# Weights loaded in six halves, later modulations moved into the first step, and three reorderings in a DiT block kernel

## The edit

The prologue loads Q, K and V weights as six halves, each with its own semaphore and its own split, ahead of x of turn 1, the MLP modulation weights and the gate weights. Those last two are staged in buffers that are free until the end of step 0 (before: in parts of `qk`), and their products move from the prologue to behind the second scores of step 0. The first shift of `h1` moves from GpSimd to VectorE. In the loop, V's third product (`values(2)`) is cut in two, and its first half runs before the second scores; one more 32-row part of the second tile's transposes goes before `att_low`. In the last step some VectorE and ScalarE operations change places. The number of split, projection and attention products is the same.

```diff
-        PARTS = [(wqkv_hi[:, :, n:n + HALF], wqkv_lo[:, :, n:n + HALF], stage_q[:, :, n:n + HALF], stage_in[0], 16)
-                 for n in range(0, INNER, HALF)]
-        PARTS += [(wqkv_hi[:, :, n * INNER:(n + 1) * INNER], wqkv_lo[:, :, n * INNER:(n + 1) * INNER], stage, stage_in[n], 16)
-                  for n, stage in ((1, stage_k), (2, stage_v))]
-        Q_PARTS, K_PARTS, V_PARTS = 2, 3, 4
+        PARTS = []
+        for section, stage in enumerate((stage_q, stage_k, stage_v)):
+            for n in range(0, INNER, HALF):
+                cols = slice(section * INNER + n, section * INNER + n + HALF)
+                PARTS.append((wqkv_hi[:, :, cols], wqkv_lo[:, :, cols], stage[:, :, n:n + HALF], stage_in[len(PARTS)], 16))
+        V_PARTS = len(PARTS)
 
...
             load_x(0, Turn(1, 0))
+            sp.dma_start(wmod1, wmod_v[:, :, 0, 0:2, :].rearrange("p c s n -> p c (s n)")).then_inc(wmod1_in, 16)
+            load_section(0)
             sp.dma_start(bmod_col[:, :], b_mod.rearrange("(m p) -> p m", p=P),
                          allow_slow_non_contiguous=True).then_inc(bmod_in, 16)
-            wqkv_v = w_qkv.rearrange("(c p) n -> p c n", p=P)
-            sp.dma_start(stage_q, wqkv_v[:, :, 0:INNER]).then_inc(stage_in[0], 16)
-            sp.dma_start(wmod2, wmod_v[:, :, 1, 0:2, :].rearrange("p c s n -> p c (s n)")).then_inc(wmod2_in, 16)
-            sp.dma_start(stage_k, wqkv_v[:, :, INNER:2 * INNER]).then_inc(stage_in[1], 16)
-            for g in range(2):
-                sp.dma_start(wmod_g[:, :, g * DIM:(g + 1) * DIM], wmod_v[:, :, g, 2, :]).then_inc(gates_w_in, 16)
-            sp.dma_start(gate_bias, b_mod.rearrange("(g s n) -> g s n", g=2, s=3)[:, 2, :].partition_broadcast(BATCH)).then_inc(gates_w_in, 16)
-            sp.dma_start(stage_v, wqkv_v[:, :, 2 * INNER:]).then_inc(stage_in[2], 16)
+            for i in range(1, V_PARTS):
+                load_section(i)
             load_x(1, Turn(2, 1))
+            for c in range(DC):
+                sp.dma_start(wmod2[c][:, :, :], wmod_v[:, c, 1, 0:2, :]).then_inc(wmod2_in, 16)
+            for c in range(DC):
+                sp.dma_start(wmod_g[c][:, :, :], wmod_v[:, c, :, 2, :]).then_inc(gates_w_in, 16)
+            sp.dma_start(gates, b_mod.rearrange("(g s n) -> g s n", g=2, s=3)[:, 2, :].partition_broadcast(BATCH)).then_inc(gates_w_in, 16)
+            for i in range(3):
+                load_small(i)
             sp.dma_start(bout_bc[:, :], b_out.partition_broadcast(P)).then_inc(consts_in, 16)
             sp.dma_start(b2_bc[:, :], b2.partition_broadcast(P)).then_inc(consts_in, 16)
             sp.dma_start(b1_col[:, :], b1.rearrange("(m p) -> p m", p=P),
                          allow_slow_non_contiguous=True).then_inc(consts_in, 16)
-            for i in range(3):
+            for i in range(3, 6):
                 load_small(i)
 
             sp.wait_ge(gates_made, 1)
             sp.dma_start(gate_rows, gates).then_inc(stored, 16)
-            for i in range(3, 6):
+            for i in range(6, 8):
                 load_small(i)
 
             sp.wait_ge(stored, 16)
             load_res(0, Turn(1, 0))
             load_gate(gate2, 1, 0, gate2_in)
-            for i in range(6, SMALL):
+            for i in range(8, SMALL):
                 load_small(i)
             load_x(2, Turn(3, 2))
...
+            def modulation(ps, w):
+                for m in range(2 * DC):
+                    for kc in range(DC):
+                        last = pe_mm(ps[:, m * BATCH:(m + 1) * BATCH], w[kc][:, m * P:(m + 1) * P], silu_t[:, kc, :],
+                                     kc == 0, kc == DC - 1)
+                last.then_inc(mod_ps, 1)
+
...
+                split(V_PARTS - 1)
+                values(0, this)
+                scores(0, this)
                 split(V_PARTS)
-                values(0, this)
-                pe.wait_ge(mod_made, 4)
-                scores(0, this)
                 values(1, this)
                 rows1_transposed(nxt)
                 values(2, this)
                 values(3, this)
                 scores(1, this)
 
-                pe.wait_ge(gates_made, 1)
+                pe.wait_ge(wmod2_in, 16 * DC)
+                modulation(dense[BANK["ln2t"]][:, :, :].rearrange("p a b -> p (a b)"), [w[:, :, :].rearrange("p s n -> p (s n)") for w in wmod2])
+                drained[BANK["ln2t"]] = (mod_made, 4)
                 project_qk(0, nxt)
+                pe.wait_ge(gates_w_in, 16 * (DC + 1))
+                for kc in range(DC):
+                    last = pe_mm(av_ps[1][0:BATCH, :], silu_t[:, kc, :], wmod_g[kc][:, :, :].rearrange("p g n -> p (g n)"),
+                                 kc == 0, kc == DC - 1)
+                last.then_inc(mod_ps, 1)
                 project_qk(1, nxt)
                 transpose_probs(0, 0, this)
                 transpose_probs(0, 1, this)
+                pe.wait_ge(gates_made, 1)
                 project_qk(2, nxt)
                 attend(0, this)
                 project_qk(3, nxt)
@@ -480,8 +505,9 @@
                 values(1, this)
                 rows1_transposed(nxt)
                 rows2_transposed(prev)
+                values(2, this, range(0, 1))
                 scores(1, this)
-                values(2, this)
+                values(2, this, range(1, 2))
                 values(3, this)
                 ff1(0, prev)
                 ff1(1, prev)
...
-            pe.wait_ge(wmod2_in, 16)
-            modulation(s_both[:, 1, :], wmod2)
-            for u in range(4):
-                if u % 2 == 0:
-                    split(1 + u // 2)
-                project_qk(u, first)
-            pe.wait_ge(gates_w_in, 48)
-
-            for kc in range(DC):
-                last = pe_mm(av_ps[1][0:BATCH, :], silu_t[:, kc, :], wmod_g[:, kc, :], kc == 0, kc == DC - 1)
-            last.then_inc(mod_ps, 1)
-            split(K_PARTS)
-            for u in (4, 5, 7, 6):
+            for n, u in enumerate((0, 1, 2, 3, 4, 5, 7, 6)):
+                if n % 2 == 0:
+                    split(1 + n // 2)
                 project_qk(u, first)
             first_step()
             split(ALL_PARTS)
...
+                act.wait_ge(v_done[3], this.made)
+                high_part(h1_hi, h1, h1_made, h1_hi_made, nxt.made)
                 take_v(3, this)
-
-                high_part(h1_hi, h1, h1_made, h1_hi_made, nxt.made)
                 exp(1, this)
                 split_high(V_PARTS + 5)
                 take_qk(0, nxt)
@@ -708,8 +717,8 @@
                 take_v(0, this)
                 take_v(1, this)
                 exp(0, this)
+                high_part(h2_hi, h2, h2_made, h2_hi_made, prev.made)
                 take_v(2, this)
-                high_part(h2_hi, h2, h2_made, h2_hi_made, prev.made)
                 take_v(3, this)
                 exp(1, this)
                 take_pt(0, 0, this)
...
             def first_step():
                 _, this, nxt = turns(dve, 0)
                 maxima(0, this)
@@ -910,10 +925,18 @@
                 scale1(1, nxt)
                 split_low(V_PARTS + 3)
                 sums(0, this)
+                h1_low(nxt)
                 maxima(1, this)
                 subtract(1, this)
-                h1_low(nxt)
+                dve.wait_ge(mod_ps, 2)
+                others = dense[BANK["ln2t"]][:, :, :].rearrange("p a b -> p (a b)")
+                modulation(SH2, 3 * DC, others[:, 0:DC * BATCH])
+                modulation(SC2, 4 * DC, others[:, DC * BATCH:2 * DC * BATCH])
                 split_low(V_PARTS + 4)
+                dve.wait_ge(mod_ps, 3)
+                dve.wait_ge(gates_w_in, 16 * (DC + 1))
+                nc.vector.tensor_tensor(gates, av_ps[1][0:BATCH, :].rearrange("p (g d) -> p g d", g=2), gates,
+                                        ALU.add).then_inc(gates_made, 1)
                 sums(1, this)
                 split_low(V_PARTS + 5)
                 split_low(V_PARTS + 6)
@@ -952,10 +975,10 @@
                 transpose_probs(0, range(1, 4), this)
                 gelu_low(2, prev)
                 gelu_low(3, prev)
-                transpose_probs(1, range(0, 1), this)
+                transpose_probs(1, range(0, 2), this)
                 att_low(0, 0, this)
                 att_low(0, 1, this)
-                transpose_probs(1, range(1, 4), this)
+                transpose_probs(1, range(2, 4), this)
                 mlp_biased(0, prev, stores)
                 mlp_biased(1, prev, stores)
                 att_low(1, 0, this)
@@ -968,14 +991,14 @@
             def last_step():
                 prev, this, _ = turns(dve, STEPS - 1)
                 ln2_stats(1, prev)
+                ln2_rows(1, prev)
                 maxima(0, this)
-                ln2_rows(1, prev)
                 subtract(0, this)
                 scale2(STEPS - 2, prev)
                 sums(0, this)
+                h2_low(prev)
                 maxima(1, this)
                 subtract(1, this)
-                h2_low(prev)
```

(87 more changed lines are left out.)

## The program it belongs to

```python
mod = silu(c) @ W_mod + b_mod                      # (64, 1, 6*256)
sh_msa, sc_msa, g_msa, sh_mlp, sc_mlp, g_mlp = split(mod, 6)
h = layernorm(x) * (1 + sc_msa) + sh_msa
q, k, v = split(h @ W_qkv, 3)                      # 16 heads of 64
a = softmax(q @ k.T / 8) @ v                       # for each head
x = x + g_msa * (a @ W_out + b_out)
h = layernorm(x) * (1 + sc_mlp) + sh_mlp
x = x + g_mlp * (gelu(h @ W1 + b1) @ W2 + b2)      # 256 -> 1024 -> 256
```

## The kernel as it stood

| | before |
|---|---|
| time, median of 3 runs | 701.39 us |
| profiled execution: time / span | 700.35 / 698.6 us |
| TensorE (PE) busy | 666.0 us, 95% |
| VectorE (DVE) busy | 523.7 us, 75% |
| ScalarE (ACT) busy | 341.8 us, 49% |
| GpSimd (POOL) busy | 266.1 us, 38% |
| mean granted TensorE clock | 0.994 of full |
| chain that ended last | PE 53%, DVE 25%, POOL 10%, issue 6%, ACT 4%, DMA 1% |
| TensorE busy, 0 to 20 / 20 to 40 / 40 to 60 us | 13.22 / 18.70 / 17.33 us |
| TensorE busy, 100 to 140 us (inside the loop) | 39.16 us |
| TensorE busy, 660 us to the end | 31.93 us |

### One profiled run, no edit

The page is one execution under the profiler, slowest core; times in us unless marked ns, Lnnn a source line. Parts: engine busy times, 40 slices in busy tenths (PEclk is TensorE's granted clock), DMA queues, the critical chain, the costliest instruction groups (busy, mean ns, idle before and its releaser), DMA issues.

```text
span 698.6 us, 20300 instructions
## 1 busy us (share of the span) xinstructions
PE 666.0 (95%) x8518; PEld 628.4 (90%) x8518; DVE 523.7 (75%) x1027; ACT 341.8 (49%) x569; POOL 266.1 (38%) x321
## 2 busy tenths in 40 slices
PE   6979999999999999999999999999999999999897
PEld 5879898989989898998989999898999989899696
DVE  4555978869697786969878696886869778695553
ACT  3545625537273462726447272553727346371543
POOL 2022525254352624524262452425345252443322
PEclk9989999999999999999999999999999999999999
DMA  8622102020110202001020100102001020100101
GB/s 272 179 67 62 47 1 76 0 75 0 30 45 0 75 0 68 7 30 45 0 75 0 48 27 15 60 0 75 0 30 45 0 75 0 60 0 30 32 1 47
DMA packets 30146, 29.70 MB, mean 43 GB/s; under 512 B 4784, under 2 KB 28272, under 8 KB 30128
## 3 DMA queue, kind: packets, MB, share of 16 engines
q1 hardware_dynamic: 30128, 29.44, 13.8%
HBM read 25.11 MB, written 4.33 MB: 42 GB/s over the span
## 4 chain that ended last, share of the span: by engine, by line
PE 53%; DVE 25%; POOL 10%; issue 6%; ACT 4%; DMA 1%; SPq 0%; POOLq 0%; DVEq 0%
PE dense L305 44%; DVE probs_t L862 10%; PE att L305 5%; DVE att_lo L870 5%; POOL rstd L1066 4%; PE scores L305 3%; POOL o_buf L1093 3%; DVE probs L782 3%; DVE row_max L778 3%; ACT att_hi L585 2%; POOL x L1095 2%; DVE o_buf L875 1%; POOL var L1064 1%; DMA qk<-in_L_cond_W_mod_dram 1%; DVE stats L792 1%
## 5 line engine op out<-in xcount | busy, mean ns | idle before, releaser
L862 DVE STREAM_TRANSPOSE probs_t<-probs 32x256 f32<-32x256 f32 x448 | 195.1, 436 | 6.8
L305 PE MATMUL dense<-h_hi,wqkv_hi 128*128 128x256 f32 x512 | 147.2, 288 | 4.0 <-DVE h_lo L835 4.0
L305 PE MATMUL dense<-h_lo,wqkv_hi 128*128 128x256 f32 x512 | 146.5, 286 | 0.0
L305 PE MATMUL dense<-h_hi,wqkv_lo 128*128 128x256 f32 x512 | 146.3, 286 | 0.0
L585 ACT ACTIVATE qk<-dense 128x512 f32<-128x512 f32 x128 | 74.4, 593 | 127.3 <-PE dense L305 127.3
L305 PEld LDWEIGHTS dense<-h_hi,wqkv_hi 128*128 128x128 f32 x512 | 99.9, 195 | 5.0 <-issue 4.9
L305 PEld LDWEIGHTS dense<-h_lo,wqkv_hi 128*128 128x128 f32 x512 | 99.9, 195 | 0.0
L305 PEld LDWEIGHTS dense<-h_hi,wqkv_lo 128*128 128x128 f32 x512 | 99.9, 195 | 0.0
L1093 POOL TENSOR_TENSOR y_buf<-y_buf,gate 128x256 f32<-128x256 f32 x31 | 22.7, 733 | 197.8 <-DVE y_buf L875 197.8
L585 ACT ACTIVATE att_hi<-att 128x512 fp32r<-128x512 f32 x64 | 34.8, 595 | 116.7 <-PE att L305 116.7
L870 DVE TENSOR_TENSOR att_lo<-att,att_hi 128x512 fp32r<-128x512 f32 x64 | 41.4, 686 | 52.9 <-ACT att_hi L585 52.9
(11 more groups left out here) (99 smaller groups left out, 1557.5 us busy)
## 6 DMA issues: line engine op xcount, KB each, us to landing
gate<-gate_rows SPq DMA_DIRECT2D x64, 128.0 KB, 3.0
x_ln<-in_x_dram SPq DMA_DIRECT2D x16, 256.0 KB, 3.0
x_res<-in_x_dram SPq DMA_DIRECT2D x16, 256.0 KB, 2.7
out_dram<-y_buf SPq DMA_DIRECT2D x15, 256.0 KB, 2.2
gelu<-in_L_cond_W_dram SPq DMA_DIRECT2D x5, 256.0 KB, 2.8
qk<-in_L_cond_W_mod_dram SPq DMA_DIRECT2D x2, 512.0 KB, 5.9
v<-in_L_cond_W_qkv_dram SPq DMA_DIRECT2D x1, 1024.0 KB, 7.6
probs<-in_L_cond_W_qkv_dram SPq DMA_DIRECT2D x1, 1024.0 KB, 8.5
```

Source lines behind the costliest of these rows:

```text
L305: return nc.tensor.matmul(ps, a, b, start=start, stop=stop)
L862: last = nc.vector.transpose(dst, src[part * BLOCK:(part + 1) * BLOCK, :, c:c + BLOCK])
```

## Expected

The prediction took TensorE, busy 95% of the span, to bound the kernel, its waits being what can be won. It summed 701.4 - 11 - 4 - 1 = 685.4 us and forecast 685.5 us, range 681.5 to 691.5.

## On the chip

The kernel now needs 2.4% less time.

The changed kernel takes 684.66 us (median of 4 executions, 683.58 to 684.95), against 701.37 us for the kernel before in the same call (701.30 to 702.01). The ratio is 0.9757, with a 95% interval of 0.974 to 0.9774: 16.7 us less. The two profiled executions differ by 698.6 - 683.2 = 15.4 us of span; the profiled one of before was a quick one, 700.35 us of time, and the profiled one of the changed kernel the longest of its four, 684.95 us. Beside the first four experiments the kernel before ran eight times; one of these executions took 1278.67 us and is left out, and the median of the other seven is 700.80 us.

What follows compares the result with a forecast made beforehand.

Steps and rivals of the forecast that it cites:

- 11 us in the loop: Loop, 14 steps: waits of 8.1 us for the subtraction and 4.0 us for transposes go; 11 us counted.
- 4 us in the prologue and step 0: Prologue and step 0: gate product of 1.86 us moved, modulations fill the h_lo wait; 4 us counted after possible losses.
- 1 us in the last step: Last step: low part of h2 before the second maxima shortens an h_lo wait, ScalarE's chain takes part back; 1 us.
- the arrival too near to the low parts of h: Loop: low parts of h come barely in time for a TensorE arriving 0.6 us earlier; 11 counted of 12.1 us.
- the slow start that the prediction feared: Prologue: TensorE idles before the first projection, which may start slow for longer; no separate size given.
- this danger for the slower side: Step 0: small weight loads behind later gates stall ScalarE's splits by 4 us and more, loop gives nothing; about 704 us; slower 0.03.
- The 4.0 us wait in step 0: Step 0: TensorE's wait for h_lo, 4.0 us, which both modulations now fill.
- The slow products behind the old wait: Step 0, behind the h_lo wait: 24 products took 5.46 us, where 12 take 1.43 at full pace; 2.6 us lost.
- the shorter wait for the low part of h2: Last step: low part of h2 made before the second maxima shortens one remaining h_lo wait; 1 us net of ScalarE's chain.

Runs made afterwards that it cites:

- the first four experiments: Kernel before with half a V product moved: 696.66 us; transposes moved: 696.69; new prologue and step 0: 698.27. Changed kernel with one weight load ahead: 683.31 us.

## Review

### Why the prediction was right

The forecast was 685.5 us (681.5 to 691.5), measured are 684.66 us. The prediction took TensorE as the engine that bounds the kernel and counted what its waits would give back: 11 us in the loop, 4 us in the prologue and step 0, 1 us in the last step. The main cause of the gain is the loop: TensorE's two waits in each of the 14 steps went, one filled and one removed, and the step fell from 41.31 to 40.59 us, 10.0 us of the 15.4 us between the two profiled executions. With the half of a V product alone the 14 steps took 4.9 us less and the kernel 696.7 us; with the moved transposes alone they took 4.9 us less too and the kernel 696.7 us, each against 700.8 us. That the sum came within 1 us is in part luck: the loop gave 1 us less than forecast and the last step up to 2 us more, and in the prologue a gain and a loss that the sum did not contain nearly cancelled.

- **The loop, forecast as 11 us: right, 10.0 us.** In each step TensorE waited 0.58 us for a subtraction of VectorE and 0.29 us for transposes of VectorE. The prediction read TensorE as the pace setter and these two waits as separate, though the chain that ended last ran through VectorE and GpSimd for a third of its length. Both held: eight instead of twelve transposes took 1.8 us out of VectorE's chain behind attention's low part, and with that edit alone the step only became 0.35 us shorter, about the wait of 0.29 us. The waits came to 12.1 us in the records and the gain to 10.0. Part of the missing 2 us is seen in TensorE's timeline of the changed kernel (start, length, product), at the first MLP product, which needs the low part of h2 (the layer norm's output for the MLP; h1 is that for Q, K and V):

```profile
113.08 0.39 PE L314 MATMUL dense<-wqkv_hi,h_lo 128*128 128x512 f32 x1
113.36 0.36 PE L314 MATMUL dense<-h_hi,w_hi 128*128 128x256 f32 x1
113.56 0.28 PE L314 MATMUL dense<-h_lo,w_hi 128*128 128x256 f32 x1
113.67 0.28 PE L314 MATMUL dense<-h_hi,w_lo 128*128 128x256 f32 x1
```

  The first short product starts 0.28 us behind the last long one and the next 0.20 us behind it; before, these distances were 0.23 and 0.11 us. The first Q and K product, which needs the low part of h1, does the same (0.17 and 0.20 us, for 0.12 and 0.12). Together that is some 0.26 us in a step. It is there too with the half of a V product alone, where TensorE comes just as early to both places, and absent with the transposes alone. With it the step adds up by the starts in TensorE's timeline. Before the second attention product 0.57 us became 0.21: 0.36 us won. From the transposes of the rows to the second scores 1.59 us became 1.68 with a half product of 0.70 in it: 0.61 us won. 0.36 + 0.61 - 0.26 = 0.71 us, times 14 is 10.0 us. So the waits were worth a little more than the records say, and the arrival too near to the low parts of h, named in the prediction, took 3.6 us, not the 1.1 us (12.1 - 11) set aside for it. VectorE's rows bear this out: in the changed kernel the low part of h2 is done at 113.21 and the first short product starts at 113.36, 0.15 us later, where before it was done 0.71 us ahead (117.92, 118.63); for h1 it is 0.15 us (116.20, 116.35) for 0.59. No run moved these operands alone, so their cost stays a reading of the rows.

- **Prologue and step 0, forecast as 4 us: the sum right (4.0 us), its parts not.** Three gains and one loss make it up. The first scores of step 0 start 3.1 us earlier (28.55, not 31.65), about half of it because the first projection starts at 13.98 instead of 15.40, which the prediction did not count. The 16 products of the second modulation, which ran until then (11.96, 3.68 us), no longer stand ahead of it, and the low part of h1 that it needs is done at 13.82, not 15.22. The gate product of 1.9 us gives most of the rest; the slow start that the prediction feared took 16 products instead of 12, some 0.4 us back. From the second scores to the transposes of the probabilities 2.2 us went, and 0.4 us between those and the second attention product. Against that, 1.7 us were lost before the output projection: the ninth small weight load had moved behind the store of the gates and the loads of x and gates, ScalarE waited 3.38 us for it, and TensorE 1.5 us for ScalarE. The prediction named this danger for the slower side and put no price on it in the sum. With that one load issued ahead the loop started 1.4 us earlier and the kernel took 683.3 us; the price is not the same in each execution, since in one trace with the late load TensorE came later by itself and did not wait.

- **The 4.0 us wait in step 0, which both modulations were to fill: half of the cause.** With the old order of h1 in step 0 and the modulations still behind the scores, TensorE waited 1.96 us and the kernel took 686.9 us. Filling and the earlier h1 are both needed. The slow products behind the old wait, which the prediction priced at 2.6 us, are gone with it: 12 products took 1.66 us, 0.14 us each, where 24 had taken 5.46, 0.23 us each. This price varies by execution, however: with the same step 0 as before, in the run with the transposes alone, that wait was the same and the transposes of the probabilities came 4.4 us after it ended, not 5.3, with a granted clock of 0.66 instead of 0.50 in the 5 us behind the wait.

- **The last step, forecast as 1 us: too small.** Between the two traces it is 1.4 us; with the last step put back the kernel took 687.4 us, 2.8 us more. The prediction priced the shorter wait for the low part of h2 (2.8 us before, 0.7 us now) and did not see that TensorE's clock can fall in it. Three of five traced executions with the old last step show it, with tails of 50.9 to 51.5 us instead of 49.9; none of the three with the new one does (48.5 us each). This fits with the medians differing by 16.7 us and the two profiled executions by 15.4: the profiled one of before, which had been spared, is 1.0 us below its median. The other executions of before have no trace, so this is not shown.

Still open: by the measured ratios (0.0060, 0.0054, 0.0048 and, for the last step, 0.9805 - 0.9757 = 0.0048 of 701 us), the half V product, the transposes, the new prologue and the last step are worth 4.2, 3.8, 3.4 and 3.4 us, 14.7 us together, where the whole gave 17.0 by its ratio. Each part's interval is about 1.3 us wide to either side, so the gap of 2.3 us may be noise. It may also be the clock, which costs most where a wait is left; no run decides it.

### What to carry to other kernels

When the bounding engine has a short wait in each step, read two rows: what it could do in that time without new operands (here half of a product whose inputs had long been there), and what the engine that it waits for does before its own wait (here four transposes that fit into 2.37 us of idle VectorE). Price the gain by the wait of the bounding engine, not by what the other engine's chain loses: 1.8 us off VectorE's chain gave 0.35 us. When work is moved later in a prologue, look for what hangs behind it in the in-order queue that issues the loads; here one load behind the store of the gates cost 1.5 us, and issuing it ahead of that gave 1.4 us back.

### What the runs showed of the hardware

TensorE starts slow and the point at which it gets fast varies for the same code. The products of the first projection start 0.21 us apart, and 0.12 us later on. With the old prologue 12, 12 and 20 of them passed before the first quick distance, with the new one 14 to 27 in five traces, at 0.21 - 0.12 = 0.09 us each. The granted clock of the stretch from 15 to 20 us reads 1.00 in all eight traces, so here the distance of the products is the row to go by. The Trainium skill ("TensorE: Matmul & The Clock Gate", the part on the HAM clock gate) says that the gate's phase is not tied to the kernel's start, and that the same kernel therefore shows different numbers of cold matmuls; the traces agree.

A wait of 2.8 us in which TensorE did next to nothing was followed by a granted clock of 1.00 in two traces and of 0.55 to 0.69 in a stretch of 3.8 to 5 us in three, with the same instructions around it. The same page has only two levels for the clock, which agrees with product distances of 0.12 and 0.21 us and nothing lasting between. Of four executions with the moved transposes alone, the one with a mean clock of 0.997 took 695.1 us, and the three with 0.992 to 0.993 took 696.5 to 697.7 us. But the mean clock does not always sort the times: with the new prologue alone an execution at 0.998 took 698.3 us and one at 0.996 took 696.6 us. A single pair of profiles is not enough to size such a stage to a microsecond.
